# Four half transposes a step for two, a later bias row, and bias passes in 11 steps of a sample

### What does this kernel compute?

```python
n = group_norm(x, 32)
q, k, v = (relu(einsum('oc,bchw->bohw', w, n) + b) for w, b in ((wq, bq), (wk, bk), (wv, bv)))
attn = softmax(einsum('bwhc,bwgc->bwhg', q, k) / sqrt(128), axis=-1)   # 256 x 256 for each column
out = einsum('bwhg,bwgc->bwhc', attn, v)
return x + relu(wfc @ out + bfc)
```

### What does the change do?

Each step's two transposes become four: for each column first its high and then its low half, each behind the semaphore count of its own column. On VectorE the bias row's five instructions move behind the statistics of the first sample. `FULL` loses three steps and gains one: the bias passes are now in 11 steps of each of the first 15 samples, no longer in 13 adjoining ones, and TensorE's loops are cut to match.

```diff
--- before.py
+++ after.py
@@ -33,9 +33,10 @@
 
 STORE, LOAD, MEASURE = 3, 4, 6
 
-
 MEASURED = [1] + [2] * 13 + [1] * 5
-FULL = [MEASURE + n for n, pieces in enumerate(MEASURED) if pieces == 2]
+
+
+FULL = [7, 9, 10, 11, 13, 14, 15, 17, 18, 19, 26]
 BEHIND = 3
 EPS = 1e-5
 
@@ -151,7 +152,7 @@
 
         def transposes(i, par):
 
-            return 8 * (i - par) + 16
+            return 16 * (i - par) + 32
 
         def wait(eng, semaphore, value):
 
@@ -190,10 +191,10 @@
                              x_dram[s, :, c * CHUNK:(c + 1) * CHUNK]).then_inc(loaded[buf][c], 16)
 
             def blocks(tile):
-                return tile.rearrange("p w a h -> p (w a h)")
+                return tile.rearrange("p a h -> p (a h)")
 
             def transposed(tile):
-                return tile.rearrange("p w a b h -> p (w a b) h")
+                return tile.rearrange("p a b h -> p (a b) h")
 
             def hold(semaphore, value):
                 wait(sp, semaphore, value)
@@ -204,12 +205,13 @@
                 if live(i - 1):
 
                     hold(u_in_psum, i - 2)
-                    hold(p_hi_done, 2 * i)
-                    sp.dma_start_transpose(transposed(pT[nxt][:, 0, :, :, :, :]),
-                                           blocks(p16[nxt][:, 0, :, :, :])).then_inc(pT_hi_in[nxt], 16)
-                    hold(p_lo_done, 2 * i)
-                    sp.dma_start_transpose(transposed(pT[nxt][:, 1, :, :, :, :]),
-                                           blocks(p16[nxt][:, 1, :, :, :])).then_inc(pT_lo_in[nxt], 16)
+                    for w in range(PAIR):
+                        hold(p_hi_done, 2 * i - 1 + w)
+                        sp.dma_start_transpose(transposed(pT[nxt][:, 0, w, :, :, :]),
+                                               blocks(p16[nxt][:, 0, w, :, :])).then_inc(pT_hi_in[nxt], 16)
+                        hold(p_lo_done, 2 * i - 1 + w)
+                        sp.dma_start_transpose(transposed(pT[nxt][:, 1, w, :, :, :]),
+                                               blocks(p16[nxt][:, 1, w, :, :])).then_inc(pT_lo_in[nxt], 16)
                 if isinstance(s, int) and (s == 0 or s == B):
                     return
 
@@ -300,19 +302,15 @@
                 for p in range(2):
                     step(base + p, p % 2, False)
                 if loads is None:
-                    stretches = [(2, PAIRS - 4, False)]
+                    stretches = [(2, PAIRS - 4, 2, ())]
                 else:
 
-                    stretches = [(2, FULL[0] - 1, False), (FULL[0] - 1, FULL[-1], True), (FULL[-1], PAIRS, False)]
-                for lo, hi, biased in stretches:
-                    if lo % 2:
-                        step(base + lo, 1, biased)
-                        lo += 1
-                    with pe.Fori(lo, hi - hi % 2, 2) as p:
-                        step(base + p, 0, biased)
-                        step(base + p + 1, 1, biased)
-                    if hi % 2:
-                        step(base + hi - 1, 0, biased)
+                    stretches = [(2, 6, 2, ()), (6, 18, 4, (0, 2, 3)), (18, 20, 2, (0,)), (20, 24, 2, ()),
+                                 (24, 26, 2, (1,)), (26, PAIRS, 2, ())]
+                for lo, hi, count, biased in stretches:
+                    with pe.Fori(lo, hi, count) as p:
+                        for n in range(count):
+                            step(base + p + n, n % 2, n in biased)
                 for p in range(stretches[-1][1], PAIRS):
                     step(base + p, p % 2, False)
 
@@ -575,6 +573,13 @@
             nc.vector.memset(ones[:, :], 1.0).then_inc(bias_done, 1)
             nc.vector.memset(bias16[:, :], 0.0).then_inc(bias_done, 1)
             nc.vector.memset(minus_half[:, :], -0.5).then_inc(half_done, 1)
+            for chunk in range(CHUNKS):
+                dve.wait_ge(loaded[0][chunk], 16)
+                for n in range(chunk * PER_CHUNK, (chunk + 1) * PER_CHUNK):
+                    last = measure(0, n)
+            last.then_inc(pieces_done, 1)
+            for part in statistics:
+                part(0, 0)
             dve.wait_ge(row_in, 2 * 16)
             nc.vector.tensor_copy(b_hi[:, :], b_row[:, :]).then_inc(bias_done, 1)
             dve.wait_ge(bias_done, 3)
@@ -582,13 +587,6 @@
             nc.vector.tensor_copy(bias16[0:1, :], b_hi[0:1, :]).then_inc(bias_done, 1)
             dve.wait_ge(bias_done, 5)
             nc.vector.tensor_copy(bias16[32:33, :], b_lo[32:33, :]).then_inc(bias_done, 1)
-            for chunk in range(CHUNKS):
-                dve.wait_ge(loaded[0][chunk], 16)
-                for n in range(chunk * PER_CHUNK, (chunk + 1) * PER_CHUNK):
-                    last = measure(0, n)
-            last.then_inc(pieces_done, 1)
-            for part in statistics:
-                part(0, 0)
             samples(dve, step, sample, N + 2)
```

### What does the profiler show before the change?

The page is one execution under the profiler, slowest core; times in us unless marked ns, Lnnn a source line. Parts: engine busy times, 40 slices in busy tenths (PEclk is TensorE's granted clock), DMA queues, the critical chain, the costliest instruction groups (busy, mean ns, idle before and its releaser), DMA issues.

```text
span 3137.0 us, 75033 instructions
## 1 busy us (share of the span) xinstructions
PE 3056.7 (97%) x19338; PEld 2327.5 (74%) x19338; DVE 2733.0 (87%) x5157; ACT 2809.6 (90%) x7172; POOL 2782.2 (89%) x2599
## 2 busy tenths in 40 slices
PE   4999999999999999999999999999999999999996
PEld 2777777777777777777777777777777777777774
DVE  5898888889888898888989889898898988889885
ACT  4999999999999999999999999999999999999995
POOL 4899898999989999898998999999899898998995
PEclk9999999999999999999999999999999999999998
DMA  7449869497694967949588595876949769496666
GB/s 245 87 89 205 188 129 257 91 223 166 152 240 89 243 147 171 218 95 261 121 192 202 110 260 107 211 177 136 254 92 229 162 152 237 87 252 137 139 148 168
DMA packets 1156402, 538.82 MB, mean 172 GB/s; under 512 B 1090178, under 2 KB 1090692, under 8 KB 1156228
## 3 DMA queue, kind: packets, MB, share of 16 engines
q1 hardware_dynamic: 1155072, 537.03, 74.2%
q10 hardware_dynamic: 1156, 0.27, 0.0%
HBM read 134.48 MB, written 134.22 MB: 86 GB/s over the span
## 4 chain that ended last, share of the span: by engine, by line
PE 92%; DVE 2%; issue 2%; POOL 2%; ACT 1%; DMA 0%; ACTq 0%; POOLq 0%; DVEq 0%; SPq 0%
PE s_ps L255 27%; PE u_ps L239 22%; PE fv_ps L273 14%; PE v_ps L239 10%; PE q_ps L239 10%; PE k_ps L239 10%; POOL p L407 1%; DVE pieces L453 1%; POOL probs_w L424 1%; ACT probs_w L352 0%; POOL x_lo L419 0%; DVE u_ps L522 0%; DMA b_row<-in_L_conv_bfc 0%; DVE negmax_w L512 0%; DVE x_sample L525 0%
## 5 line engine op out<-in xcount | busy, mean ns | idle before, releaser
L407 POOL TENSOR_TENSOR p<-probs_w,p 128x512 f16<-128x512 f32 x1024 | 1172.5, 1158 | 136.1 <-ACT p L327 135.8
L424 POOL TENSOR_TENSOR probs_w<-probs_w,rsum_w 128x512 f32<-128x512 f32 x1024 | 1043.4, 1040 | 126.3 <-DVE rsum_w L497 122.6
L352 ACT ACTIVATE probs_w<-s_ps,negmax_w 128x256 f32<-128x256 f32 x2048 | 940.4, 471 | 103.1 <-DVE negmax_w L512 78.0
L255 PE MATMUL s_ps<-k,q 128*128 128x256 f32 x4096 | 969.2, 379 | 1.6 <-ACT q L358 1.6
L512 DVE TENSOR_REDUCE negmax_w<-s_ps 128x2 f32<-128x512 f32 x1024 | 704.8, 691 | 285.5 <-PE s_ps L255 264.9
L255 PEld LDWEIGHTS s_ps<-k,q 128*128 128x128 f32 x4096 | 738.3, 190 | 88.0 <-ACT q L358 3.0
L239 PE MATMUL u_ps<-pT,fv_hi 128*128 128x256 f16 x4096 | 776.8, 273 | 12.3 <-DVE x_sample L525 7.1
L327 ACT ACTIVATE p<-probs_w 128x512 f16<-128x512 f32 x1024 | 636.2, 621 | 27.0 <-POOL probs_w L424 24.2
L419 POOL TENSOR_TENSOR x_lo<-xn,x_hi 128x512 f16<-128x512 f32 x512 | 593.9, 1160 | 6.8 <-ACT x_hi L345 6.8
L273 PEld LDWEIGHTS fv_ps<-wT,v 128*128 128x128 f32 x4096 | 537.7, 192 | 73.4
L239 PE MATMUL u_ps<-pT,fv_lo 128*128 128x256 f16 x2048 | 558.8, 273 | 0.0
(11 more groups left out here) (59 smaller groups left out, 3397.3 us busy)
## 6 DMA issues: line engine op xcount, KB each, us to landing
x_sample<-in_x SPq DMA_DIRECT2D x256, 512.0 KB, 4.9
out_x<-x_sample SPq DMA_DIRECT2D x256, 512.0 KB, 3.3
pT<-p SPq DMA_TRANSPOSE x1024, 3.2
w_raw<-in_L_conv_wq ACTq DMA_DIRECT2D x1, 64.0 KB, 4.4
w_raw<-in_L_conv_wk ACTq DMA_DIRECT2D x1, 64.0 KB, 5.6
w_raw<-in_L_conv_wv ACTq DMA_DIRECT2D x1, 64.0 KB, 6.6
w_raw<-in_L_conv_wfc ACTq DMA_DIRECT2D x1, 64.0 KB, 7.7
b_row<-in_L_conv_bfc ACTq DMA_DIRECT2D x2, 0.5 KB
```

The costliest lines, as they stand in the source:

```text
L255: last = nc.tensor.matmul(s_ps[w][:, a * H:(a + 1) * H], q32[:, w, a * 128:(a + 1) * 128], k32[:, w, :], start=True, stop=True)
L352: last = nc.scalar.activation(probs[par][w][:, a, :], s_ps[w][:, a * H:(a + 1) * H], ACT.Exp, bias=negmax[w][:, a:a + 1], accum_out=sums[w ...
L407: nc.gpsimd.tensor_tensor(p16[par][:, 1, w, :, :], probs[par][w][:, :, :], p16[par][:, 0, w, :, :], ALU.subtract).then_inc(p_lo_done, 1)
L424: nc.gpsimd.tensor_tensor(probs[par][w][:, :, :], probs[par][w][:, :, :], rsum[w][:, :].rearrange("p (a o) -> p a o", o=1).to_broadcast([1 ...
```

### How long did it take before?

| | before |
|---|---|
| median time | 3136.49 us |
| time of the profiled execution | 3138.82 us |
| its span | 3137.0 us |
| TensorE (PE) busy | 3056.7 us, 97% |
| VectorE (DVE), ScalarE (ACT), GpSimd (POOL) busy | 87%, 90%, 89% |
| bias products | 390, 273 ns each in the records |
| one-instruction and two-instruction ends of a step on VectorE | 195 of 719 ns, and 317 of 750 + 728 ns |
| issue of a store and of a load on the queue | 0.43 and 0.35 us |
| queue waits for TensorE's sum, for the high half, for the low half | 702.1, 568.1, 28.8 us |

### Faster or slower?

Slower: a run takes 4.8% more time than it did.

The changed kernel took 3290.11 us (3287.31 to 3291.13, 4 runs) against 3137.49 us before, 1.0482 times as long (95% interval 1.047 to 1.0495): 153 us slower. Its profiled execution has a span of 3287.7 us.

The account below looks back on a forecast made before the run. TensorE, busy 97% of the span, was taken to bound the kernel. 3136.5 us minus 6.6 (bias passes), 9.5 (start) and about 1 (sample boundary), with nothing for the transposes, gave 3119 us, range 3111 to 3131.

Parts of the forecast that it names:

- 1 us at sample boundaries: At the boundaries between samples: about 1 us saved, added to the sum without a derivation.
- the one on the transposes: On the issuing queue: a half transpose holds it about half of a whole one's 1.27 us; TensorE gains nothing.
- the strongest way to slower: Each half holds the queue 1.27 us, about 6.1 us a step; loads slip in 16 steps; about 3150 us; slower 0.08.
- Fewer passes: On TensorE: eleven biased steps instead of thirteen in fifteen samples, 30 x 0.22 = 6.6 us saved.
- The start: First sample: VectorE's statistics begin with the first chunk, end near 26 instead of 36 us; first product earlier, 9.5 us counted.
- the two-instruction end of more steps on VectorE: In steps losing the bias pass VectorE pays 0.75 us more, within about 1 us of idle time; nothing charged.

### Why was the prediction wrong?

The prediction said 3119 us, from 6.6 us of bias passes saved, 9.5 us at the start and 1 us at sample boundaries; it took the four transposes for free. The changed kernel took 3290 us.

**The main cause: a transpose holds the queue that issues it for a nearly fixed time.** The step that failed is the one on the transposes: a whole one holds the issuing queue for 1.27 us, and "its half should hold it for about half that", so that four would hold it no longer than two. A half of 64 KB holds the sync queue for 1.20 us, a whole of 128 KB for 1.24 or 1.27 us, and a transpose of only 4 KB, put in for the purpose, for 1.11 us. Cutting two into four thus nearly doubled the issue time. In the steps that also store and load a chunk, one round of the queue then takes 6.72 us, and TensorE, which needs 5.87 or 6.09 us for a step, waits for transposed probabilities, 120.0 us in all against 3.1 us before. With the four transposes alone on the kernel before the time was 3261.8 us, 122.5 us more than its 3139.2 us; with the two put back in the changed kernel it was 3145.1 us. With three transposes in the changed kernel a round that hardly waits took 5.51 us, and the time was 3137.3 us: nothing was lost while the round could stay below TensorE's step. The first sample, whose steps have no store or load, lost nothing with four either.

**The way to the other side was named and underrated.** The prediction named the full hold for each half as the strongest way to slower, gave about 3150 us, and left it a chance of 0.08. The mechanism was right and its size too small: it took a round of about 6.1 us, adding little to the holds themselves, while the queue also spends about 1.05 us a round between its six issues. It also let the lag show as late loads, while it came through late transposes, which TensorE reads directly in the next step.

**"Fewer passes" was right in its price and wrong in what came with it.** Without its bias pass a step takes 5.87 instead of 6.09 us in the traces, so the 6.6 us were there. But TensorE's new loops cost more: with the 11 biased steps and these loops alone the kernel took 3153.8 us, 15 us more than before. TensorE stopped six times, up to 3.1 us each and 18.1 us in all, when the outer loop turned back for the next two samples. Behind a stop the granted clock was mostly at the lower of its two levels, 1.2 and not 2.4 GHz (0.54 over 3.7 us, in the kernel with both whole transposes put back), and the eight products there took 3.64 instead of 1.89 us. The kernel before has no such stop of TensorE; it waits there 1.3 us at most and 7.1 us in all, for VectorE. An estimate from these figures, 18.1 us of stops and six times 1.75 us behind them, less the 7.1 us and the 6.6 us, gives 14.9 us, near the 15 us measured. The 1 us at sample boundaries is not seen: the turns between samples cost time instead. The prediction charged nothing for TensorE's code. Instruction loading is the likely reason: one queue of that kind moved 1.47 MB in 90 packets instead of 0.20 MB in 12, and one of these packets starts within 0.5 us of the beginning of each stop. The Trainium skill says, in Runtime: NRT & Kernel Launch, section Instruction fetch mechanics, that a taken branch to a target outside the pages at hand forces a DMA fetch of that page before execution can go on. The stop of 3.1 us at the turn of the loop and the 90 packets agree with that; no run here measured how much code may stand between a turn and its target.

**The start was right, a little large.** Forecast were 9.5 us; the first product came 8.3 us earlier (35.18 for 43.50 us), and the later bias row alone made the kernel 9 us faster, 3130.1 us. VectorE's 32 statistics ended at 27.58 us rather than near 26 us, because the first sample was in later than assumed: its last load was issued at 9.2 us and landed 17.0 us later, at 26.3 us and not by about 25 us, and the last two statistics started only then. The estimate had added the shortest landing time of the next sample's 16 loads, 14.9 us, to the issue of the first of them.

**That the two-instruction end of more steps on VectorE costs nothing held.** With both whole transposes put back TensorE lost its time to the stops at the turns, and never waited for VectorE's sum; the steps that lost their bias pass ran at 5.87 us.

**What stays open.** The four transposes cost 122.5 us on the kernel before and 145 us on top of the other two parts. For a part of the 22 us between, the traces show a likely source, the loading of instructions for TensorE's new loops. In the changed kernel 78 of the 2048 transposes hold the queue for over 1.4 us, up to 2.49 us, and 75 of these overlap one of the 90 packets of the instruction queue that grew with these loops. With the four transposes alone there are 12 such packets, and 13 transposes over 1.4 us. From the first store to the last load of a sample, over the 14 samples that have both, what the long holds take beyond 1.20 us each adds up to 15 us, against 1.4 us. No run had the four transposes and the new loops without these packets, so that they are the cause is not shown.

### What carries over to other kernels?

Count a queue like an engine: add up its issue holds and the gaps between them for one step, and compare the sum with the step of the engine that bounds the kernel. Splitting a transpose for an earlier start pays its hold again, at each of the sizes measured here, so it is free only as long as the sum stays below that step, and useless where nobody waits for the first half. When an unrolled loop is cut into more pieces to save a few instructions, look at the bounding engine at the turn of the outer loop as well as inside the steps.

### What did the runs show of the hardware?

The hold of a transpose at the sync queue hardly depends on its size (1.11 us for 4 KB, 1.20 us for 64 KB, 1.24 or 1.27 us for 128 KB), while a plain load of 512 KB on the same queue holds it for 0.35 us. And at the turn of a long loop TensorE can stop for about 3 us without any wait on another engine, with the granted clock at 0.54 in the 3.7 us behind it and the eight products there taking 3.6 instead of 1.9 us.
